# A four-layer decoder on eight cores: the geodesic unit norm on ScalarE, relative position scores added by VectorE, and a new order on all engines

## The chip, the cores and the metric

One Trainium2 chip, eight cores. The batch of 16 is split, two sequences to a core, and every core runs the same program on its own two; nothing is exchanged between cores. The metric is the device time of one execution in microseconds, that of the slowest core.

## The reference

`x` is 16 x 128 x 128 in f32, and a context of the same shape goes with it. Four pre-norm layers, each with self-attention, cross-attention and a feed-forward part, each added to `x`; attention has 16 heads of 8.

```python
# layer 0: rotary attention, retention, butterfly MLP (9 stages up, 9 down)
# layer 1: spectral filter whose constants come from the fractal dimension of
#          batch 0's first tokens, and a Golay code; masked cross-attention;
#          mixture of 8 linear experts, top 2
# layer 2: relative-position attention, cross-attention, mixture of experts
def rel_attention(x):                     # scores: AC + rel_shift(BD)
    AC = (q + u_bias) @ k.T
    BD = rel_shift((q + v_bias) @ r.T)    # row i of BD shifted by i places
    return softmax((AC + BD) * scale) @ v
# layer 3: geodesic attention, single-head cross-attention, mixture of 8 MLPs
def geodesic_attention(x):
    q, k = l2norm(q), l2norm(k)           # t / max(sqrt(sum t*t), eps), per head
    g = arccos(clip(q @ k.T))
    w = (1 + g) ** -3.2
    return normalise(w) @ v
```

## The kernel before

A core works on three *lanes*: lanes 0 and 1 are its two sequences of 128 tokens, and lane 2, the head lane, is the first 8 tokens of batch 0, which every core takes through layer 0 by itself, since layer 1's filter needs the fractal dimension of them. Tokens stand on the 128 partitions, or features after a transpose. The tiles `own` (one PSUM bank a lane) hold projections and products, the four banks `core` hold scores in groups of four heads, 128 x 512. A digit behind a name in an order (`own0`, `pT1`) is the lane.

Each engine's program is a set of Python generators: one for each lane, which goes through all layers, and side programs. A string of digits in the table `ORDER`, one for each engine, says which generator issues its next step; `interleave()` walks it. Engines run in order, so a step that waits holds all that stands behind it. The side programs of TensorE (digits 3 to 8) are the butterfly's stage products up (L1768) and down (L1775), the position table, the fractal dimension's sums, products that lift weights (L1840), and *fillers* (L1755), 128 x 128 products of which nothing is used, put where TensorE would wait. On VectorE: the mask, products across butterfly halves, copies of the down stages (L1892), the position table (L1900), the fractal chain (L1911 to L1962), bias rows. On ScalarE: copies of the up stages (L1980), two logarithm and sine steps of the fractal chain (L1991 to L1997), copies of lifted weights (L2004). On GpSimd: lifting, `rs` = (variance)^-0.5 of the layer norms (L1512, 128 x 1), key expansion. On SyncE (SP): loads at the start, and in layer 2 the skew.

*Relative scores (layer 2).* TensorE makes the position scores BD (`position_scores`, L431) in eight 128 x 512 pieces, VectorE and ScalarE copy them to `sx` and `pT` (L912, L1278), SyncE writes them to a DRAM scratch `shift` (L1720, two planes) and reads them back with a row stride that is one short, which skews them, into `dshift`, which is `sx` again (L1732). Then `added_positions` (L448) multiplies the identity with `dshift` into the score bank, `scores` (L457) adds the query-key products on top, VectorE takes the maximum of each head and subtracts it (L904, L905), TensorE transposes (`transposed_scores`, L466), and ScalarE takes the exponentials (L1284). The cross-attentions run over the same lines.

*Geodesic attention (layer 3).* ScalarE squares q and k (`unit_squares`, L1325) and copies v (L1326); VectorE sums the squares by head into `n2` and takes the maximum with 1e-24 (`unit_rows`, L1043, L1044); GpSimd takes `n2` to the power −0.5 (`unit_norms`, L1518); VectorE refines that by one Newton step (L1052 to L1055) and multiplies (L1062); TensorE transposes (L679), ScalarE copies the unit rows (`take_unit_rows`, L1330). Products of them give cosines (L476), which VectorE clips (L1069). ScalarE then takes logarithms (L1345, L1347, in two halves of 8 heads), which VectorE subtracts (L1075), then tanh and arctan (L1355, L1360), then the kernel values by Ln and Exp (L1368, L1372). ScalarE's functions come from table sets; `use_tables(name)` issues an ACT_TABLE_LOAD (L1492) when the set differs from the last. Around that stand lane 0's mixture of layer 2 (eight scaled sums L1006, gate copy L1302) and lane 1's layer 3.

The tail is layer 3's mixture of eight MLPs (L626, L638 and eight sums L1006 for each lane).

Of the kernel before, what the change touches and what calls it, by code (L numbers as in the profile page):

```python
# [24 lines left out]
HEADS = 16  # L25
# [28 lines left out]
SCALES = (2, 4, 8, 16, 32)  # L54
LANE_RANGE = range(LANES)
# [7 lines left out]
        "1230143330112401220051100101011001100110011001100",  # L63
    "sync":
        "11211000001",
    "tensor":
        "111111011111011021014311311313000012000000210434134320022222220120222222727242023420104202512071"
        "081678067077816011171080180708808110111111881018110180010100001118010088101000010101080118801880"
        "880110111110811018888088088808800000888088888808888811881111118111111111810000000010010101108011"
        "000110111111801008000088888188180010800000088111180801011001111001801018108110000081801008111011"  # L70
        "088800000800118188888188888101881810180881880108088180180101818801801110101001010100110000010000"
        "000110118888",
    "vector":
        "121102201108811111111008151800000000321218155121111512222222244422452022024225220020500000606277"
        "117777777107170777777717770101011110101000000111111110000101000111111101101111110101011011111010"
        "000000000000000110001100000111111111111110000000011111111000000111110100001000110000010110100111"
        "111101000010110101111111111110000000011001111000100011000101100100000010010101111011111000001110"
        "100110000111010010111110011111000000000000001011100000000111101",
    "scalar":
        "101111213313300100033322122220235012201550115445041015000555110110111100001010101011111011000000"  # L80
        "001111111001010001111100100001101010100011110010000111010101010001011110110010011011001100001100"
        "00100101",
# [35 lines left out]
def decoder_program(nc, dram, cols, out):  # L118

    with ExitStack() as whole:  # L120
# [47 lines left out]
        rows_copied = lane_sems("rows_copied")  # L168
# [179 lines left out]
        class TensorStages:  # L348
# [387 lines left out]
            def relative_attention(self, u):  # L736
# [7 lines left out]
                for half in range(2):  # L744
                    groups = range(half * GROUPS // 2, half * GROUPS // 2 + GROUPS // 2)
                    for g in groups:
                        yield self.added_positions(u, g)
# [1493 lines left out]
```

## Time and profile before

| | |
|---|---|
| median of 3 runs | 302.92 us (302.39 to 303.04) |
| profiled execution | 300.9 us, span 299.1 us on the slowest core |
| spans of the eight cores | 295.8 to 299.1 us |
| busy: TensorE, VectorE, ScalarE, GpSimd | 249.5 (83%), 170.0 (57%), 115.1 (38%), 50.3 us (17%) |
| granted TensorE clock, mean of the slowest core | 0.886 |

A window's row gives, for a stretch of the span, each engine's busy time and instruction count, the granted TensorE clock as a share of 2.4 GHz, and what the DMA engines did. A timeline's row is one group of an engine's instructions, with the idle time just ahead of it in brackets and what ended that. PE is TensorE, DVE VectorE, ACT ScalarE, POOL GpSimd, SP SyncE; `out<-in` names the tiles.

### The profile page before, as it was taken

Reading aid. Unit: us, or ns where it says so; the run is one execution under the profiler, and the core shown is the slowest. Engines: PE = TensorE matmul, PEld = TensorE weight load, DVE = VectorE, ACT = ScalarE, POOL = GpSimd, SP = SyncE. Lnnn points to the kernel's source line nnn. Section 1 sums busy time; section 2 is a strip of 40 time slices with the busy share of each in tenths; the row PEclk is TensorE's granted clock in tenths of the full one; section 3 lists DMA queues with packets and bytes.
Section 4 is the critical chain, followed back from the end, with each engine's and each line's share of the span. In section 5 each row is a group of like instructions: output and inputs, shape, how many; then the busy total and the mean of one; then the engine's idle time right before and its main releaser. Section 6 shows DMA issues by size and latency. Waiting matters only on the chain.

```text
span 299.1 us, 4562 instructions; the slowest of 8 cores (295.8 to 299.1 us)
## 1 busy us (share of the span) xinstructions
PE 249.5 (83%) x1770; PEld 173.8 (58%) x1770; DVE 170.0 (57%) x495; ACT 115.1 (38%) x246; POOL 50.3 (17%) x72
## 2 busy tenths in 40 slices
PE   6659899998899988999999997992831549899996
PEld 6347597675456654466446674561310138789996
DVE  2492578778356568811748777982652646543113
ACT  1113143348513142340214443330385997334230
POOL 4762020032210002010101112007035000100000
PEclk9787989999996999889999999998555556999999
DMA  6999950000000000269640000000000000000000
GB/s 184 308 346 339 334 208 5 0 1 3 0 1 2 0 2 0 45 173 256 143 88 2 1 2 0 2 1 0 0 0 1 2 0 0 2 0 2 0 2 18
DMA packets 11319, 18.52 MB, mean 62 GB/s; under 512 B 561, under 2 KB 9793, under 8 KB 10657
## 3 DMA queue, kind: packets, MB, share of 16 engines
q1 hardware_dynamic: 11298, 18.23, 20.7%
q8 instruction: 14, 0.23, 0.3%
q14 instruction: 7, 0.06, 0.1%
HBM read 14.95 MB, written 3.28 MB: 61 GB/s over the span
## 4 chain that ended last, share of the span: by engine, by line
PE 57%; DVE 18%; ACT 12%; POOL 5%; DMA 3%; issue 2%; SPq 1%; DVEq 0%; ACTq 0%
PE core L457 6%; PE own L1755 6%; PE core L466 5%; PE own L638 5%; PE core L626 5%; POOL hs L1518 4%; PE own L484 4%; DVE pT L905 4%; DVE hs L904 3%; DMA bias_rest<-in_biases 3%; PE core L431 3%; ACT L1492 3%; PE core L1768 3%; PE core L448 2%; PE core L1775 2%
## 5 line engine op out<-in xcount | busy, mean ns | idle before, releaser
L1755 PEld LDWEIGHTS own<-first 128*128 128x128 f32 x220 | 34.8, 220 | 15.1 <-issue 14.8
L1755 PE MATMUL own<-first 128*128 128x128 f32 x220 | 42.3, 318 | 0.0
L1512 POOL TENSOR_TENSOR rs<-mv,minus_half 128x1 f32<-128x1 f32 (+1 forms) x27 | 15.0, 557 | 155.9 <-DVE mv L842 155.9
L904 DVE TENSOR_REDUCE hs<-core 128x4 f32<-128x512 f32 (+1 forms) x44 | 27.9, 635 | 14.5 <-PE core L457 14.3
L466 PE MATMUL core<-first,pT 128*128 128x128 f32 x160 | 28.0, 312 | 5.8 <-DVE pT L905 5.8
L1284 ACT ACTIVATE sx<-core 128x512 f32<-128x512 f32 (+1 forms) x44 | 24.0, 560 | 20.4 <-PE core L466 19.0
L905 DVE TENSOR_TENSOR pT<-core,hs 128x512 f32<-128x512 f32 (+1 forms) x44 | 28.3, 644 | 1.2
L466 PEld LDWEIGHTS core<-first,pT 128*128 128x128 f32 x160 | 21.4, 162 | 11.2 <-DVE pT L905 9.8
L484 PE MATMUL own<-sx,v 128*32 128x128 f32 (+1 forms) x416 | 20.1, 281 | 5.4 <-DVE v L1096 5.4
L1239 ACT COPY xnT<-own 128x128 f32<-128x128 f32 (+1 forms) x24 | 6.2, 257 | 41.6 <-PE own L365 41.6
L1006 DVE SCALAR_TENSOR_TENSOR x_all<-own,gate,x_all 128x128 f32<-128x128 f32 x32 | 11.2, 349 | 18.5 <-PE own L638 17.7
L457 PE MATMUL core<-kX,qk 32*128 32x512 f32 (+1 forms) x88 | 21.5, 613 | 0.0
L484 PEld LDWEIGHTS own<-sx,v 128*32 128x32 f32 (+1 forms) x416 | 13.9, 113 | 12.7 <-DVE v L1096 7.4
L1525 POOL TENSOR_TENSOR kX<-qk,first 128x512 f32<-128x512 f32 x10 | 10.8, 1078 | 47.5 <-ACT qk L1251 43.4
L626 PE MATMUL core<-xnT,later 128*128 128x128 f32 x128 | 16.7, 276 | 0.0
L626 PEld LDWEIGHTS core<-xnT,later 128*128 128x128 f32 x128 | 15.4, 192 | 0.1
L848 DVE TENSOR_SCALAR xn<-x_all,mv,rs 128x128 f32<-128x128 f32 (+2 forms) x27 | 10.0, 369 | 7.8 <-POOL rs L1512 7.3
L679 PE MATMUL own<-first,pT 128*128 128x128 f32 x4 | 1.4, 448 | 14.8 <-DVE pT L1062 14.8
L1518 POOL TENSOR_TENSOR hs<-hs,minus_half 128x32 f32<-128x32 f32 x2 | 11.8, 5884 | 7.7 <-DVE hs L1044 7.7
L365 PE MATMUL own<-first,xn 128*128 128x128 f32 (+1 forms) x24 | 7.7, 322 | 5.9 <-DVE xn L848 4.0
L1492 ACT ACT_TABLE_LOAD x9 | 11.5, 1283 | 1.5 <-PEq L2227 0.7
L431 PE MATMUL core<-rel,qvT 32*128 32x512 f32 x32 | 11.3, 625 | 0.5 <-DVE sx L912 0.4
(266 smaller groups left out, 441.3 us busy)
## 6 DMA issues: line engine op xcount, KB each, us to landing
later<-in_later SPq DMA_DIRECT2D x1, 2404.5 KB, 21.4
later<-in_later SPq DMA_DIRECT2D x1, 2244.0 KB, 27.5
stages<-in_stages SPq DMA_DIRECT2D x2, 1024.0 KB, 13.4
later<-in_later SPq DMA_DIRECT2D x1, 2048.0 KB, 32.7
sx<-shift SPq DMA_DIRECT2D x8, 256.0 KB, 5.3
shift<-sx SPq DMA_DIRECT2D x4, 384.0 KB, 5.6
shift<-pT SPq DMA_DIRECT2D x4, 384.0 KB, 4.8
stages<-in_stages SPq DMA_DIRECT2D x2, 512.0 KB, 9.5
```

The costliest lines, as they stand in the source:

```text
L431: nc.tensor.matmul(bank(b), qvT[u][group_rows(g), later:later + SEQ], head_positions(later)[group_rows(g), :], start=True, stop=True)\
L457: nc.tensor.matmul(by_head(out, PER_GROUP), qk[u][group_rows(g), 0:n], masked_keys(u)[group_rows(g)], start=mask is None, stop=True).then_ ...
L466: last = nc.tensor.transpose(out, rows, ident)
L484: last = nc.tensor.matmul(own[u][rows:rows + 32, t * 128:t * 128 + n], v32[u][0:n, pair, 2 * b:2 * b + 2, :], sx[u][0:n, h * 128:h * 128 + ...
L626: last = nc.tensor.matmul(plane(bank(2 * u + e % 2), c), field("L3_ffn_W1")[:, a:a + 128], xnT[u][:, :], start=True, stop=True)
L904: yield from self.after(nc.vector.tensor_reduce(m, s, AX, ALU.max))
L905: nc.vector.tensor_tensor(group_heads(summed[u], g, n), s, per_head(m, n), ALU.subtract)\
L1284: nc.scalar.activation(group_heads(sx[u], g, n), group_heads(core, g, n), ACT.Exp, scale=HSCALE)\
L1492: nc.scalar.preload_act_table_set(name)
L1512: nc.gpsimd.tensor_tensor(rs[u][0:n, 1:2], mv[u][0:n, 1:2], minus_half[0:n, :], ALU.pow).then_inc(rstd_ready[u], 1)
L1518: nc.gpsimd.tensor_tensor(hs[u][:, 2 * HEADS:4 * HEADS], hs[u][:, 0:2 * HEADS], minus_half[:, :].to_broadcast([SEQ, 2 * HEADS]), ALU.pow). ...
L1755: nc.tensor.matmul(filler_out[:, 0:128], ident, ident, start=True, stop=True)
```

## The change

1. GpSimd's `unit_norms` goes. ScalarE gets one of its own after `unit_squares`: r = Ln(2^30 n2), then r = Exp(−0.5 r). VectorE's Newton step carries the factor: −0.5 becomes −0.5 · 2^30, and the last multiplication takes 2^15 with it. Its wait for the copy of v is gone.
2. `added_positions` goes from TensorE. VectorE's `relative_scores` does three operations a group: score bank plus `dshift` into `pT`, maximum, subtraction. The waits for the skewed data move to VectorE with it.
3. In five ScalarE steps `use_tables` stands ahead of the wait. The order has 13 table loads instead of 9.
4. All `ORDER` strings are new; on every engine the head lane's steps of layer 0 come first.

```diff
@@ ORDER @@
     "sync":
-        "11211000001",
+        "12101010001",
...
     "scalar":
-        "101111213313300100033322122220235012201550115445041015000555110110111100001010101011111011000000"
...
+        "213222222333233321031111201001050001144151400115100550050515511001111100000101010101111111000000"
...
@@ TensorE @@
-            def added_positions(self, u, g):
-
-                if g == 0:
-                    self.wait(bd_back[u], 32)
-                if g == GROUPS // 2:
-                    self.wait(bd_back_late[u], 32)
-                self.take_bank(g, probs_ready[u], g + 1)
-                nc.tensor.matmul(bank(g), ident, dshift[u][:, g * 512:g * 512 + 512], start=True, stop=False)
...
@@ VectorE @@
+            def relative_scores(self, u, g):
+
+                self.wait(scores_psum[u])
+                if g == 0:
+                    self.wait(bd_back[u], 32)
+                if g == GROUPS // 2:
+                    self.wait(bd_back_late[u], 32)
+                at = slice(g * 512, g * 512 + 512)
+                s, m = by_head(summed[u][:, at], PER_GROUP), hs[u][:, g * PER_GROUP:g * PER_GROUP + PER_GROUP]
+                yield from self.after(nc.vector.tensor_tensor(summed[u][:, at], bank(g), dshift[u][:, at], ALU.add))
+                yield from self.after(nc.vector.tensor_reduce(m, s, AX, ALU.max))
+                nc.vector.tensor_tensor(s, s, per_head(m, SEQ), ALU.subtract).then_inc(shift_ready[u], 1)
+                yield
...
-                self.wait(rows_copied[u])
-                nc.vector.tensor_tensor(rows(tok[u][:, 0:256]), rows(own[u][:, 0:256]), per_head(r, HDIM), ALU.mult)\
+                nc.vector.scalar_tensor_tensor(out=rows(tok[u][:, 0:256]), in0=rows(own[u][:, 0:256]),
+                                               scalar=LN_SHIFT ** 0.5, in1=per_head(r, HDIM), op0=ALU.mult, op1=ALU.mult)\
...
@@ ScalarE @@
             def exponentials(self, u, g, n=SEQ):
 
+                use_tables(EXP_LN)
                 self.wait(shifted_psum[u])
-                use_tables(EXP_LN)
...
+            def unit_norms(self, u):
+                self.seen.next(var_ready[u], 7)
+                use_tables(EXP_LN)
+                self.wait(var_ready[u])
+                n2, r = hs[u][:, 0:2 * HEADS], hs[u][:, 2 * HEADS:4 * HEADS]
+                self.link(nc.scalar.activation(r, n2, ACT.Ln, scale=LN_SHIFT))
+                nc.scalar.activation(r, r, ACT.Exp, scale=-0.5).then_inc(rstd_ready[u], 1)
+                self.seen.next(var_ready[u], 2)
...
@@ GpSimd @@
-            def unit_norms(self, u):
-
-                self.wait(var_ready[u])
-                nc.gpsimd.tensor_tensor(hs[u][:, 2 * HEADS:4 * HEADS], hs[u][:, 0:2 * HEADS],
-                                        minus_half[:, :].to_broadcast([SEQ, 2 * HEADS]), ALU.pow).then_inc(rstd_ready[u], 1)
```

What the new strings move shows in the order of each engine's instructions. Lines of the changed kernel are its own; `x2` is two in a row.

**ScalarE, start of the geodesic attention**, before, from the transposed norm of lane 1 on:

```order
L1239 COPY xnT1<-own1 128x128
L1325 ACTIVATE pT1<-own1 128x256
L1326 COPY v321<-own1 128x8x2x8
L1330 COPY qk1<-own1 128x256
L1302 COPY qk0<-own0 8x128
L1345 ACTIVATE pT1<-sx1,first 128x1024
L1347 ACTIVATE sx1<-sx1,first 128x1024
L1239 COPY xnT0<-own0 128x128
L1345 ACTIVATE pT1<-sx1,first 128x1024
L1347 ACTIVATE sx1<-sx1,first 128x1024
L1325 ACTIVATE pT0<-own0 128x256
L1326 COPY v320<-own0 128x8x2x8
```

And now:

```order
L1321 COPY v321<-own1 128x8x2x8
L1297 COPY qk0<-own0 8x128
L1328 ACTIVATE hs1<-hs1 128x32
L1329 ACTIVATE hs1<-hs1 128x32
L1334 COPY qk1<-own1 128x256
L1234 COPY xnT0<-own0 128x128
L1320 ACTIVATE pT0<-own0 128x256
L1321 COPY v320<-own0 128x8x2x8
L1328 ACTIVATE hs0<-hs0 128x32
L1329 ACTIVATE hs0<-hs0 128x32
L1349 ACTIVATE pT1<-sx1,first 128x1024
L1351 ACTIVATE sx1<-sx1,first 128x1024
```

Lane 0's gate copy (`qk0<-own0 8x128`) stood behind lane 1's unit rows (`qk1<-own1 128x256`) and now stands ahead of lane 1's norm (`hs1<-hs1`); lane 0's squares and norm stood behind lane 1's logarithms (`pT1<-sx1,first`) and now stand ahead of them.

**SyncE, the skew of layer 2**, before (`shift<-` is a write, `<-shift` a read, `sx` the first plane and `pT` the second; `in_lifted` a load of a row of weights):

```order
L1720 DMA shift_1<-sx1 64x8x192 x2
L1720 DMA shift_1<-pT1 64x8x192 x2
L1708 DMA later<-in_lifted 1x4488
L1732 DMA sx1<-shift_1 64x8x128 x4
L1720 DMA shift_0<-sx0 64x8x192 x2
L1720 DMA shift_0<-pT0 64x8x192 x2
L1732 DMA sx0<-shift_0 64x8x128 x4
```

And now:

```order
L1719 DMA shift_1<-sx1 64x8x192 x2
L1707 DMA later<-in_lifted 1x4488
L1719 DMA shift_1<-pT1 64x8x192 x2
L1719 DMA shift_0<-sx0 64x8x192 x2
L1731 DMA sx1<-shift_1 64x8x128 x2
L1719 DMA shift_0<-pT0 64x8x192 x2
L1731 DMA sx1<-shift_1 64x8x128 x2
L1731 DMA sx0<-shift_0 64x8x128 x4
```

Lane 0's two writes stood behind lane 1's four reads; now its first stands ahead of them and its second between them.

**TensorE, the filter of layer 1**, before. `own0<-w_down` is lane 0's butterfly MLP (its second half; `own0<-xnT0,up_mine` the first), `core<-first,fractal_tile` makes the filter's matrix `circ`, and `own<-xnT,circ` up to `own<-later,qk` is a lane's filter and code:

```order
L562 MATMUL own0<-w_down,pT0 128x128 x4
L373 MATMUL own0<-bias_bf,ones_bf 128x128
...
L1831 MATMUL core<-first,fractal_tile 128x128
...
L570 MATMUL own1<-xnT1,circ 128x128
L575 MATMUL own1<-attT1,later 24x128
...
L570 MATMUL own0<-xnT0,circ 128x128
L590 MATMUL own1<-circ,xnT1 128x128
L591 MATMUL own1<-later,qk1 128x128
L373 MATMUL own1<-bias_bf,ones_bf 128x128
```

And now:

```order
L1830 MATMUL core<-first,fractal_tile 128x128
...
L545 MATMUL own0<-xnT0,up_mine 128x128 x4
...
L553 MATMUL own0<-w_down,pT0 128x128 x4
L373 MATMUL own0<-bias_bf,ones_bf 128x128
L561 MATMUL own1<-xnT1,circ 128x128
...
L581 MATMUL own1<-circ,xnT1 128x128
L582 MATMUL own1<-later,qk1 128x128
...
L561 MATMUL own0<-xnT0,circ 128x128
```

Lane 0's MLP stood ahead of the filter's matrix and now stands between it and lane 1's filter; lane 0's filter began in the middle of lane 1's and now begins behind its end.

## Rows read from the trace of the kernel before

**Rows 1.** windows over the stages: window, length, busy us (x instructions) of each engine, PEclk, DMA

```profile
0.00:87.80 87.80, 74.85 (x563) 53.93 (x563) 53.51 (x166) 31.43 (x78) 24.05 (x49) 0.92 0.45 147
115.30:143.80 28.50, 27.61 (x127) 15.92 (x125) 12.15 (x34) 7.71 (x20) 3.18 (x4) 0.94 0.56 137
143.80:193.70 49.90, 45.89 (x386) 29.48 (x386) 38.47 (x88) 18.10 (x44) 6.37 (x8) 1.00 0.13 29
193.70:262.70 69.00, 41.89 (x249) 26.04 (x250) 37.29 (x115) 38.99 (x61) 14.48 (x7) 0.68 0.00 1
262.70:299.10 36.40, 33.48 (x288) 32.35 (x286) 10.88 (x46) 11.52 (x25) 0.55 (x1) 1.00 0.02 5
```

**Rows 2.** the same view, the slice from 220 to 230

```profile
220.00:230.00 10.00, 0.92 (x3) 0.29 (x2) 2.73 (x7) 6.56 (x8) 6.34 (x1) 0.50 0.00 0
```

**Rows 3.** the page's costliest groups: GpSimd's power in layer 3

```profile
L1518 POOL TENSOR_TENSOR hs<-hs,minus_half 128x32 f32<-128x32 f32 x2 | 11.8, 5884 | 7.7 <-DVE hs L1044 7.7
```

**Rows 4.** VectorE's timeline, geodesic stretch: start, us, line, operation, [idle before, releaser]

```profile
202.85 0.74 DVE L1006 SCALAR_TENSOR_TENSOR x_all<-own,gate,x_all 128x128 f32<-128x128 f32 x2
...
208.43 0.19 DVE L1052 SCALAR_TENSOR_TENSOR hs<-hs 128x32 f32<-128x32 f32 x1 [4.84 <-POOL hs L1518]
...
216.03 0.29 DVE L934 TENSOR_TENSOR x_all<-x_all,own 128x128 f32<-128x128 f32 x1 [1.18 <-PE own L612]
```

**Rows 5.** ScalarE's timeline, the same stretch

```profile
213.88 0.26 ACT L1302 COPY qk<-own 8x128 f32<-8x128 f32 x1 [3.19 <-PE own L606]
214.89 1.15 ACT L1345 ACTIVATE pT<-sx,first 128x1024 f32<-128x1024 f32 x1 [0.76 <-DVE sx L1069]
...
230.30 0.37 ACT L1330 COPY qk<-own 128x256 f32<-128x256 f32 x1 [3.71 <-PE own L679]
...
240.71 1.28 ACT L1492 ACT_TABLE_LOAD   x1
242.00 2.00 ACT L1355 ACTIVATE sx<-pT 128x1024 f32<-128x1024 f32 x2
...
249.56 2.17 ACT L1372 ACTIVATE sx<-sx 128x512 f32<-128x512 f32 x4
```

**Rows 6.** groups of ScalarE's instructions: busy, mean ns, idle before and releaser

```profile
L1492 ACT ACT_TABLE_LOAD x9 | 11.5, 1283 | 1.5 <-PEq L2227 0.7 <-PE own L554 0.7
...
L1316 ACT ACTIVATE gate<-gate 128x8 f32<-128x8 f32 x6 | 1.8, 300 | 0.8 <-DVE gate L976 0.5
```

**Rows 7.** groups of all engines, layer 2 (115.3 to 193.7)

```profile
L1755 PE MATMUL own<-first 128*128 128x128 f32 x101 | 17.6, 303 | 0.0
...
L905 DVE TENSOR_TENSOR pT<-core,hs 128x512 f32<-128x512 f32 x23 | 15.9, 690 | 0.6
...
L448 PE MATMUL core<-sx,first 128*128 128x512 f32 x16 | 7.8, 612 | 0.0
```

**Rows 8.** SyncE's queue and VectorE in layer 2, and the page's DMA issues (KB, us to landing)

```profile
132.82 2.63 SPq L1732 DMA_DIRECT2D sx<-shift  x4
...
143.81 0.69 DVE L904 TENSOR_REDUCE hs<-core 128x4 f32<-128x512 f32 x1 [3.84 <-PE core L457]
...
sx<-shift SPq DMA_DIRECT2D x8, 256.0 KB, 5.3
```

**Rows 9.** timelines of the front: stage products, the head lane's x, the sine, lane 1's filter

```profile
23.98 1.91 PE L1775 MATMUL core<-wide_in,stages 128*128 128x128 f32 x8
...
45.51 1.06 PE L1775 MATMUL core<-w_down,stages 128*128 128x128 f32 x8
...
65.54 0.28 DVE L939 TENSOR_TENSOR x_all<-x_all,own 8x128 f32<-8x128 f32 x1 [0.43 <-PE own L373]
...
74.81 0.19 ACT L1997 ACTIVATE fractal_tile<-fractal_tile 128x1 f32<-128x1 f32 x1
...
76.72 0.46 PE L570 MATMUL own<-xnT,circ 128*128 128x128 f32 x2 [0.16 <-ACT xnT L1239]
...
81.44 0.48 PE L591 MATMUL own<-later,qk 24*128 24x128 f32 x2
```

More of the change, by code:

```diff
@@ L54 @@
 SCALES = (2, 4, 8, 16, 32)
+LN_SHIFT = 2.0 ** 30
 LANE_RANGE = range(LANES)
@@ L743, in relative_attention @@
                         yield self.position_scores(u, g, later)
[L744 to L747, printed above, removed]
-                    for g in groups:
-                        yield self.scores(u, g, dshift)
-                yield self.cross_keys(u, "L2_xattn")
-                for g in range(GROUPS):
-                    yield self.transposed_scores(u, g)
-                for g in range(GROUPS):
-                    yield self.weighted_values(u, g)
-                yield self.values_transpose(u)
+                yield from self.attention(u, after_scores=lambda u, n: self.cross_keys(u, "L2_xattn"))
                 self.wait(att_ready[u])
@@ L1051, in unit_apply @@
                 n2, r, t = (hs[u][:, i * 2 * HEADS:(i + 1) * 2 * HEADS] for i in range(3))
-                yield from self.after(nc.vector.scalar_tensor_tensor(out=t, in0=n2, scalar=-0.5, in1=r,
+                yield from self.after(nc.vector.scalar_tensor_tensor(out=t, in0=n2, scalar=-0.5 * LN_SHIFT, in1=r,
                                                                      op0=ALU.mult, op1=ALU.mult))
@@ L1171, in relative_attention @@
                     yield self.take_positions(u, g)
-                yield from self.attention(u)
+                for g in range(GROUPS):
+                    yield from self.relative_scores(u, g)
                 yield from self.normalise(u)
@@ L1325, in unit_squares @@
                 nc.scalar.activation(squares[u], own[u][:, 0:256], ACT.Square).then_inc(h_ready[u], 1)
-                nc.scalar.copy(value_slots(u)[:, :, :, 0:HDIM], in_pairs(own[u][:, 256:384])).then_inc(rows_copied[u], 1)
+                nc.scalar.copy(value_slots(u)[:, :, :, 0:HDIM], in_pairs(own[u][:, 256:384]))
+            def unit_norms(self, u):
+                self.seen.next(var_ready[u], 7)
+                use_tables(EXP_LN)
+                self.wait(var_ready[u])
[3 more added lines that the diff above has]
+                self.seen.next(var_ready[u], 2)
             def take_unit_rows(self, u):
@@ L1451, in geodesic_attention @@
                 yield self.unit_squares(u)
+                yield self.unit_norms(u)
                 yield self.take_unit_rows(u)
@@ L1512, in norm @@
                 nc.gpsimd.tensor_tensor(rs[u][0:n, 1:2], mv[u][0:n, 1:2], minus_half[0:n, :], ALU.pow).then_inc(rstd_ready[u], 1)
-                self.seen.next(rstd_ready[u])
-            def unit_norms(self, u):
-                self.wait(var_ready[u])
-                nc.gpsimd.tensor_tensor(hs[u][:, 2 * HEADS:4 * HEADS], hs[u][:, 0:2 * HEADS],
-                                        minus_half[:, :].to_broadcast([SEQ, 2 * HEADS]), ALU.pow).then_inc(rstd_ready[u], 1)
                 self.seen.next(rstd_ready[u])
@@ L1634, in lane @@
                     yield p.norm(u)
-                    yield p.unit_norms(u)
+                    p.seen.next(var_ready[u])
+                    p.seen.next(rstd_ready[u])
                     yield p.norm(u)
```

36 lines of the change are left out of this document (17 added, 19 removed).

## Prediction

> **What bounds the kernel now.** I read the windows first, cut where one stage of the kernel hands over to the next [rows 1]. Up to the first cross-attention scores of layer 1 (87.8 us) TensorE is busy for 74.9 us. In layer 2 (115.3 to 193.7) it is again the busiest, but 17.6 of its 73.5 us are 101 fillers that compute nothing [rows 7]: the chain there runs through VectorE and the skew by DMA. The last 36.4 us are expert matmuls almost without a gap. The odd stretch is 193.7 to 262.7, layer 3's geodesic attention: 69.0 us in which TensorE is busy for 41.9, ScalarE for 39.0, VectorE for 37.3, GpSimd for 14.5. Nothing is full, so it is a chain of waits. The granted clock is 0.68 there, and 0.50 from 220 to 230, where TensorE worked 0.92 of 10 us [rows 2]; 0.50 is the lower of its levels, 1.2 of 2.4 GHz.
>
> The timelines of that stretch name the links. GpSimd's power over 128x32 runs twice at 5.88 us [rows 3]. On VectorE the first one ends 4.84 us of idle at 208.43; two of lane 0's eight expert sums are issued at 202.85 and the other six stand behind that wait, though they need nothing of it, so lane 0's x is finished only at 216.03 [rows 4]. Lane 0 therefore starts its own geodesic attention late, and ScalarE, which is in order, stands 3.71 us at 230.30 for lane 0's rows with lane 1's kernel values queued behind them [rows 5].
>
> **The change, part by part.** The profiled execution took 300.9 us (span 299.1 and 1.8 outside it), 2.0 under the median of 302.9. Differences are worked out on it and put on the median.
>
> *Unit norm.* Two GpSimd operations of 5.88 go. ScalarE gains two Ln and two Exp of 128x32. No row has this form; the nearest are an Exp of 128x8 at 0.30 and a copy of 128x256 at 0.37 [rows 5, 6], so 0.3 to 0.4 each, about 0.7 for the pair. The gain is not the difference of 5.2. In ScalarE's new order the copy of lane 0's gates stands ahead of lane 1's Ln, and that copy waits for VectorE's gates and a TensorE transpose; in the old order it waited 3.19 us at 213.88 [rows 5]. Lane 1's first logarithm, now at 214.89, is 21.2 us into the stretch; I take 19.0, so −2.2 (0 to −5.2). No table load stands between Ln and its neighbours: the order has none from the last cross-attention exponentials to the arctangents.
>
> *The geodesic chain behind it.* Lane 0's expert sums no longer wait behind the power, and its rows are copied before lane 1's arctangents. From lane 1's first logarithm to lane 0's last exponential ScalarE now takes 249.56 + 2.17 − 214.89 = 36.8 us. The 3.71 us wait goes, and 1.3 of what lies between the two halves of lane 1's logarithms: −5.0 (−3 to −6). From the last exponential to the first expert matmul are 262.7 − 251.7 = 11.0 us; lane 1's result is now copied ahead of lane 0's kernel values instead of behind them: −1.9 (0 to −5.5). The three make −9.1. What is late next is ScalarE itself, full for these 31.8 us.
>
> *Tables.* The order has 13 table loads instead of 9 at 1.28 [rows 6]. The new ones, 4 × 1.28 = 5.1 us, lie in the front around the butterfly MLPs and are counted there. In the geodesic stretch their number stays, and they follow busy work, so that issuing them ahead of a wait hides little. After the load at 240.71 the next activation starts at 242.00, 1.29 later [rows 5]. The Trainium skill, ScalarE: Activation LUTs, section What ACT_TABLE_LOAD costs, speaks against the change: it adds a drain of about 1.38 us to each load, 2.66 in all, so that four loads would be 10.6. On the activation that follows, the row shows no drain.
>
> *Position scores.* Sixteen matmul records of the identity, 7.8 us, leave TensorE, and eight operations of 128x512 join VectorE. The subtraction takes 0.690 there [rows 7], and I give the added operation 0.70: +5.6. TensorE's time was filled by fillers around it, so its 7.8 us are worth only what stood between the skewed data and VectorE. Lane 1's four reads are issued in 2.63 us from 132.82, the first two by about 134.1, and land 5.3 later, at 139.4; VectorE began at 143.81 [rows 8]. Now the scores can stand ready in PSUM: −4.4. But on SyncE's queue lane 0's first writes now stand ahead of lane 1's reads, and lane 0's second writes between them; if these hold the reads, the 4.4 are lost, so 0 to −4.4. From 143.8 to 193.7 VectorE is busy for 38.5 of 49.9 [rows 1]. With 5.6 more it is 44.1, and of the 11.4 idle I leave 7.8, as lane 0's data comes earlier than now: +2.0 (+5.6 with the idle time unchanged, −4 at best). Sum −2.4.
>
> *The front.* The 8-token head lane goes first on every engine. Ahead of its MLP no longer stand the two lanes' attentions, 8 × 2 × 0.69 = 11.0 us of VectorE [rows 7] and about 2 around them, so its x, ready at 65.8 [rows 9], should be ready at 53. From there the fractal chain took 9.2 us to the end of its sine, 75.0 [rows 9]; bare, that would be 62. In the new order attention groups, norms and copies of both lanes stand between its small operations, so I take 72 (62 to 75). From the sine to the first cross-attention scores there are now 87.8 − 75.0 = 12.8 us. In the new order lane 0's butterfly MLP with its own table load (1.28) comes between the filter's matrix and lane 1's filter, and lane 0's filter begins behind lane 1's instead of beside it: 81.9 − 76.7 = 5.2 more, from the filter's first matmul to the end of its last [rows 9]. So 19.3, and 72 + 19.3 = 91.3: **+3.5** (−3 to +9).
>
> *The rest of layer 1, and the tail.* The same operations in nearly the same order: 0. The tail keeps its 36.4 us, 33.5 of them TensorE [rows 1].
>
> The sum is +3.5 − 2.4 − 9.1 = −8.0. 300.9 becomes 292.9, and the median 302.9 becomes **294.9**.
>
> **The rivals.** *Slower: TensorE's clock in the front.* A stage product of eight matmuls took 1.91 us at 23.98 and 1.06 at 45.51 [rows 9]. Before, twelve of the fourteen come behind the lanes' attention; now they run from the start, between the head's 8-column matmuls, while TensorE waits for the copies out of PSUM. If it is granted 1.2 GHz for those twelve, they cost 12 × 0.85 = 10.2 more: 294.9 + 10.2 = 305.1. It decides from the point at which the first cross-attention scores come later than 91.3 + 8.0 = 99.3. For it: the early product did run at nearly half the pace. Against it: the head's chain is short, and idle time behind it can take a part. 0.12.
>
> *The unit norm's gain is given back.* Ln waits behind the gate copy and the chain behind keeps its waits, −3.5 instead of −9.1: 300.5. For it: the copy's wait of 3.19; against: lane 0's sums are free of the power. 0.14.
>
> *VectorE becomes the bound of layer 2.* Reads held by lane 0's writes (0 instead of −4.4) and idle time unchanged (+5.6 instead of +2.0): 8.0 more, 302.9, no change. For it: 38.5 of 49.9 busy; against: 11.4 us idle to take from. 0.08.
>
> *The norm isn't cheap, as the change says.* Table loads around each Ln would put 2 × 1.28 into the chain (297.5); loads that held ScalarE for twice their row would make four new ones dearer by 5.1 (300.0). The drain that the Trainium skill states in the section above would be of this kind. The order shows no such loads, and rows 5 no such hold. 0.02.
>
> *The front gains.* If the lanes' work fits around the fractal chain, 62 + 19.3 = 81.3; TensorE's 74.9 busy us leave little room below 85, so −3 instead of +3.5: 288.4. 0.10.
>
> **The numbers.** The forecast has 0.54. I call no change what lies within 0.2%, 0.6 us, about what a measurement of this kernel can tell. The slow clock gives most of the 0.12 slower; VectorE as the bound falls below, within and above: same 0.05, faster 0.83. For eight in ten the range reaches from 288.5 (the front gaining) to 303.0 (VectorE as the bound); outside are the slow clock and the far ends of the unknown costs.
>
> **What would show it.** Right: first cross-attention scores near 91; Ln and Exp under 0.4 each; lane 0's x of layer 2 finished about 12 us into the geodesic stretch instead of 22; no wait of ScalarE over 1 us between the first logarithm and the last exponential; 69.0 become 60, layer 2's 78.4 become 76. Wrong: first scores past 99 with stage products at 1.9; layer 2 longer than 78.4 with VectorE never idle; an Ln that starts later than 14 us into the stretch.

## The result, and the profile after

| | before | after |
|---|---|---|
| median (lowest to highest) | 302.98 us (302.39 to 303.33, 4 runs) | 291.61 us (289.09 to 294.12, 4 runs) |
| ratio, 95% interval | | 0.960 [0.952, 0.968] |
| spans of the eight cores, profiled execution | 295.8 to 299.1 | 282.2 to 289.2 (control) |

The changed kernel is faster by 4%. It was run once more as a control among the experiments (median 292.53, ratio 0.961), and the rows below are of that control's profiled execution: 290.98 us, span 289.2 on its slowest core, again core 2. One of the four changed runs (294.12) and two of the control's six (294.70, 295.35) fell in a slower state that the kernel before shows too; medians include such runs, and every ratio compares the other runs alone. Where a number is called the median of the cores, the same hand-overs were read in the traces of all eight, and the median of the eight times or lengths was taken.

The windows, cut at the same hand-overs as [rows 1] but with layer 2's start joined to layer 1, and with the geodesic stretch in three parts (to lane 1's first logarithm, to the last exponentials, to the first expert matmul):

```profile
0.00:87.40 87.40, 76.44 (x565) 55.86 (x565) 50.72 (x166) 36.19 (x82) 23.93 (x49) 0.90 0.47 148
87.40:145.30 57.90, 49.85 (x250) 27.30 (x249) 29.05 (x83) 15.66 (x40) 5.76 (x8) 0.77 0.24 59
145.30:196.00 50.70, 45.32 (x388) 32.31 (x389) 43.53 (x95) 18.37 (x43) 5.46 (x8) 0.93 0.18 38
196.00:213.20 17.20, 14.75 (x99) 8.73 (x96) 13.88 (x50) 5.27 (x18) 1.10 (x2) 1.00 0.00 1
213.20:244.40 31.20, 21.46 (x93) 14.03 (x94) 16.99 (x38) 30.95 (x36) 0.55 (x1) 0.51 0.00 1
244.40:253.00 8.60, 7.67 (x79) 6.28 (x79) 5.57 (x28) 2.90 (x13) 1.10 (x2) 0.98 0.00 0
```

The rest, from 253.0 to the end, is the tail. Layer 2 ends where VectorE divides lane 1's last attention, at 195.97 here; before, that operation starts at 193.46, 0.2 us ahead of the cut in [rows 1], and the table goes by it. Against the forecast's terms:

| stretch | forecast | core 2: before, after, change | median of the cores |
|---|---|---|---|
| to the first cross-attention scores | +3.5 | 87.8, 87.4, −0.4 | −1.2 |
| to VectorE's first relative group | −4.4 | 56.0, 57.9, +1.9 | −3.7 |
| rest of layer 2 | +2.0 | 49.7, 50.7, +1.0 | +3.8 |
| geodesic attention | −9.1 | 69.2, 57.0, −12.2 | −12.2 |
| tail | 0 | 36.4, 36.2, −0.2 | −0.2 |
| sum | −8.0 | 299.1, 289.2, −9.9 | |

Medians of single stretches don't add up exactly: from the first cross-attention scores to the end of layer 2, taken together, the median core takes 0.6 more (104.7 to 105.3). All of the gain is in the geodesic stretch, but for about 1 us in the front. ScalarE's timeline there:

```profile
206.18 0.25 ACT L1297 COPY qk<-own 8x128 f32<-8x128 f32 x1
206.84 0.23 ACT L1328 ACTIVATE hs<-hs 128x32 f32<-128x32 f32 x1 [0.41 <-DVE hs L1038]
207.10 0.23 ACT L1329 ACTIVATE hs<-hs 128x32 f32<-128x32 f32 x1
209.20 0.37 ACT L1334 COPY qk<-own 128x256 f32<-128x256 f32 x1 [1.87 <-PE own L670]
...
213.20 1.15 ACT L1349 ACTIVATE pT<-sx,first 128x1024 f32<-128x1024 f32 x1 [0.80 <-DVE sx L1063]
...
218.02 1.28 ACT L1497 ACT_TABLE_LOAD   x1
219.32 2.00 ACT L1359 ACTIVATE sx<-pT 128x1024 f32<-128x1024 f32 x2
...
242.25 2.17 ACT L1376 ACTIVATE sx<-sx 128x512 f32<-128x512 f32 x4
```

Ln and Exp take 0.23 each, where GpSimd's power took 5.88 [rows 3]. From the first logarithm at 213.20 to the last exponential's end at 244.42 ScalarE waits for nothing, and it is busy for 30.95 of 31.20 us: the 3.71 at 230.30 [rows 5] is gone. Lane 0's x, on VectorE, ends 11.4 us into the stretch instead of 22.9 [rows 4]; seven of its eight sums are done when the norm's input is, and none waits for the norm any more:

```profile
205.06 1.12 DVE L1000 SCALAR_TENSOR_TENSOR x_all<-core,gate,x_all 128x128 f32<-128x128 f32 x3
...
207.09 0.29 DVE L928 TENSOR_TENSOR x_all<-x_all,own 128x128 f32<-128x128 f32 x1
207.44 0.19 DVE L1046 SCALAR_TENSOR_TENSOR hs<-hs 128x32 f32<-128x32 f32 x1
```

In the front, the head lane's x (VectorE) and the end of the sine (ScalarE), ended at 65.8 and 75.0 before [rows 9] and end at 52.1 and 68.3 now:

```profile
51.80 0.27 DVE L933 TENSOR_TENSOR x_all<-x_all,own 8x128 f32<-8x128 f32 x1
...
68.10 0.19 ACT L1996 ACTIVATE fractal_tile<-fractal_tile 128x1 f32<-128x1 f32 x1
```

The stage products, all of one line (ns least, median and most, first and last start), are quick: forty-eight at a median of 275 ns, and only the first eight slower.

```profile
L1774 PE MATMUL core<-w_down,stages x48: 274/275/377, 24.1 to 36.4; 128*128 128x128 f32 x48
L1774 PE MATMUL core<-wide_in,stages x8: 274/421/579, 21.4 to 23.0; 128*128 128x128 f32 x8
```

Layer 2 is the stretch that changed its character. VectorE's start of the relative groups, then SyncE's queue ahead of it:

```profile
145.34 0.69 DVE L904 TENSOR_TENSOR pT<-core,sx 128x512 f32<-128x512 f32 x1 [5.68 <-DMA sx<-shift]
...
147.40 0.68 DVE L904 TENSOR_TENSOR pT<-core,sx 128x512 f32<-128x512 f32 x1
```

```profile
135.77 1.25 SPq L1719 DMA_DIRECT2D shift<-sx  x2
137.12 3.41 SPq L1731 DMA_DIRECT2D sx<-shift  x2
140.63 1.27 SPq L1719 DMA_DIRECT2D shift<-pT  x2
```

VectorE now waits for the skewed data itself, 5.68 us, and a group of three operations takes 2.06 us from one start to the next. TensorE stands meanwhile. Its first transposes, on core 0 and on core 2:

```profile
138.31 1.12 PE L457 MATMUL core<-first,pT 128*128 128x128 f32 x4 [7.00 <-DVE pT L906]
...
147.54 1.12 PE L457 MATMUL core<-first,pT 128*128 128x128 f32 x4 [4.60 <-DVE pT L906]
```

On the other seven cores than core 2 that wait is 6.9 to 7.4 us. And the cores of this one execution differ. The whole of layers 1 and 2 from the first cross-attention scores (the three rows are cores 0, 2 and 5):

```profile
85.20:191.10 105.90, 90.28 (x638) 58.09 (x638) 72.82 (x178) 34.07 (x83) 11.19 (x15) 0.89 0.21 51
...
87.40:196.00 108.60, 95.17 (x638) 59.60 (x638) 72.58 (x178) 34.02 (x83) 11.22 (x15) 0.84 0.21 49
...
87.30:189.80 102.50, 85.78 (x638) 55.70 (x638) 72.47 (x178) 34.11 (x83) 11.19 (x15) 0.95 0.22 52
```

The same 638 matmuls, and 102.5 us at a mean clock of 0.95 against 108.6 at 0.84. With two levels, 1.0 and 0.5, that is (1 − 0.95) / 0.5 of 102.5, about 10 us, and about 35 us at the lower one. Before, core 2 had about 11 us of it (0.95 over 105.7). In layer 2 by line (busy, mean ns):

```profile
L431 PE MATMUL core<-rel,qvT 32*128 32x512 f32 x32 | 16.7, 1103 | 0.0
...
L1754 PE MATMUL own<-first 128*128 128x128 f32 x72 | 14.1, 329 | 0.0
```

There are 72 fillers where there were 101 [rows 7]. On core 2 the granted clock falls to 0.50 at about 118, behind a stretch (108 to 116) in which TensorE was busy for 6.4 of 8 us, and the position scores then take 1103 ns each instead of 625; so the skew's writes are late, and VectorE's first group, at 135.9 to 139.7 on the other cores, comes at 145.34. Why core 2 fell there isn't shown: core 5, busy for 6.3 us in the same 8, kept 1.00 until about 124. And the late group is not all that makes it the slowest core: core 7, whose group came at 139.7, took 55.6 us from there to the end of layer 2 against 50.6 on core 2, and ended at 288.5.

### The profile page after: what moved, and what is told of

The parts are those of the page before. It is cut to its first block, busy times and chain, and to the rows that moved or that the text cites. A ratio compares the mean times of both kernels' runs of the same rounds, so it can differ in the third digit from the quotient of the medians.

```text
span 292.3 us, 4544 instructions; the slowest of 8 cores (282.6 to 292.3 us)
## 1 busy us (share of the span) xinstructions
PE 248.2 (85%) x1754; PEld 177.9 (61%) x1754; DVE 169.6 (58%) x503; ACT 121.0 (41%) x254; POOL 38.6 (13%) x70
## 4 chain that ended last, share of the span: by engine, by line
PE 54%; ACT 17%; DVE 15%; DMA 6%; SPq 4%; issue 2%; POOL 1%; DVEq 0%; ACTq 0%
PE core L448 6%; PE own L1754 5%; PE own L629 5%; PE core L617 5%; PE core L457 5%; PE core L431 4%; ACT L1497 4%; PE own L475 4%; DMA bias_rest<-in_biases 3%; DVE pT L885 3%; PE core L1774 3%; PE core L1767 3%; DVE hs L884 3%; DMA sx<-shift 2%; DVE x_all L1000 2%
## 5 line engine op out<-in xcount | busy, mean ns | idle before, releaser
L1754 PEld LDWEIGHTS own<-first 128*128 128x128 f32 x220 | 36.7, 235 | 13.1 <-issue 12.2
L1754 PE MATMUL own<-first 128*128 128x128 f32 x220 | 43.2, 330 | 0.0
L1517 POOL TENSOR_TENSOR rs<-mv,minus_half 128x1 f32<-128x1 f32 (+1 forms) x27 | 15.7, 582 | 162.2 <-DVE mv L822 162.2
L884 DVE TENSOR_REDUCE hs<-core 128x4 f32<-128x512 f32 (+1 forms) x36 | 22.4, 623 | 10.3 <-PE core L448 10.3
L448 PE MATMUL core<-kX,qk 32*128 32x512 f32 (+1 forms) x88 | 24.0, 640 | 0.2
L885 DVE TENSOR_TENSOR pT<-core,hs 128x512 f32<-128x512 f32 (+1 forms) x36 | 22.6, 629 | 0.9
L1000 DVE SCALAR_TENSOR_TENSOR x_all<-own,gate,x_all 128x128 f32<-128x128 f32 x32 | 11.2, 349 | 15.4 <-PE own L629 14.5
L828 DVE TENSOR_SCALAR xn<-x_all,mv,rs 128x128 f32<-128x128 f32 (+2 forms) x27 | 9.2, 344 | 8.5 <-POOL rs L1517 7.8
L431 PE MATMUL core<-rel,qvT 32*128 32x512 f32 x32 | 13.7, 901 | 0.0
L365 PEld LDWEIGHTS own<-first,xn 128*128 128x128 f32 (+1 forms) x24 | 3.7, 156 | 12.6 <-issue 5.0
L904 DVE TENSOR_TENSOR pT<-core,sx 128x512 f32<-128x512 f32 x8 | 5.5, 685 | 8.8 <-DMA sx<-shift 8.4
```

Source lines behind the costliest of these rows:

```text
L431: nc.tensor.matmul(bank(b), qvT[u][group_rows(g), later:later + SEQ], head_positions(later)[group_rows(g), :], start=True, stop=True)\
L448: nc.tensor.matmul(by_head(out, PER_GROUP), qk[u][group_rows(g), 0:n], masked_keys(u)[group_rows(g)], start=mask is None, stop=True).then_ ...
L884: yield from self.after(nc.vector.tensor_reduce(m, s, AX, ALU.max))
L885: nc.vector.tensor_tensor(group_heads(summed[u], g, n), s, per_head(m, n), ALU.subtract)\
L1000: return nc.vector.scalar_tensor_tensor(out=self.x[u], in0=y, scalar=gate[u][:, e:e + 1], in1=self.x[u], op0=ALU.mult, op1=ALU.add)
L1517: nc.gpsimd.tensor_tensor(rs[u][0:n, 1:2], mv[u][0:n, 1:2], minus_half[0:n, :], ALU.pow).then_inc(rstd_ready[u], 1)
```

## The experiments

**The unit norm, back on GpSimd in the new order.**

```diff
@@ changed kernel, ScalarE and GpSimd @@
-                self.link(nc.scalar.activation(r, n2, ACT.Ln, scale=LN_SHIFT))
-                nc.scalar.activation(r, r, ACT.Exp, scale=-0.5).then_inc(rstd_ready[u], 1)
+                nc.gpsimd.tensor_tensor(hs[u][:, 2 * HEADS:4 * HEADS], hs[u][:, 0:2 * HEADS],
+                                        minus_half[:, :].to_broadcast([SEQ, 2 * HEADS]), ALU.pow).then_inc(rstd_ready[u], 1)
```

> The changed kernel with its new order, but the unit norm back on GpSimd as a power, behind the layer norm of the same lane. Theory (the power's own time is what the geodesic stretch loses): two powers of 5.9 us come back, lane 1's fully on the chain, lane 0's half hidden behind lane 1's logarithms: about 5 us slower than the changed kernel, 296 to 298. Rival (the new order on VectorE and ScalarE makes the gain, whoever takes the norm): within 1 us of 291.6.

302.71 us, ratio 0.994 [0.990, 0.999]. The geodesic stretch is 66.2 us as the median of the cores, 9.3 more than with Ln and Exp. ScalarE's timeline and then GpSimd's, on the slowest core:

```profile
208.50 0.25 ACT L1298 COPY qk<-own 8x128 f32<-8x128 f32 x1
216.72 0.37 ACT L1326 COPY qk<-own 128x256 f32<-128x256 f32 x1 [7.97 <-PE own L671]
...
222.39 1.15 ACT L1341 ACTIVATE pT<-sx,first 128x1024 f32<-128x1024 f32 x1 [2.79 <-DVE sx L1064]
```

```profile
209.21 5.43 POOL L1514 TENSOR_TENSOR hs<-hs,minus_half 128x32 f32<-128x32 f32 x1 [3.40 <-DVE hs L1039]
```

ScalarE stands 7.97 us for lane 1's unit rows, and then 2.79 for lane 1's clipped cosines. The theory had the direction and about half the size; the rival, that the order makes the gain by itself, falls.

**The unit norm alone, in the old order.**

```diff
@@ kernel before @@
+                self.link(nc.scalar.activation(r, n2, ACT.Ln, scale=LN_SHIFT))
+                nc.scalar.activation(r, r, ACT.Exp, scale=-0.5).then_inc(rstd_ready[u], 1)
...
-                nc.gpsimd.tensor_tensor(hs[u][:, 2 * HEADS:4 * HEADS], hs[u][:, 0:2 * HEADS],
-                                        minus_half[:, :].to_broadcast([SEQ, 2 * HEADS]), ALU.pow).then_inc(rstd_ready[u], 1)
```

> The kernel before with nothing but the unit norm on ScalarE (Ln and Exp right behind each lane's squares, all other instructions in the old order). Theory: each lane's wait for the power falls from 5.9 to about 0.8 us, lane 0's expert sums and its rows move up with it, and the 3.7 us wait of ScalarE goes: about 7 us of the 12 that the geodesic stretch gained, 296. Rival (the order makes the gain): 301 or more.

294.56 us, ratio 0.969 [0.961, 0.978]. The window of the geodesic stretch on its slowest core, and two rows of ScalarE in it:

```profile
195.90:256.80 60.90, 40.31 (x249) 24.84 (x249) 37.24 (x115) 39.92 (x66) 2.71 (x5) 0.72 0.00 1
```

```profile
210.77 0.26 ACT L1302 COPY qk<-own 8x128 f32<-8x128 f32 x1 [2.80 <-PE own L606]
211.78 1.15 ACT L1354 ACTIVATE pT<-sx,first 128x1024 f32<-128x1024 f32 x1 [0.75 <-DVE sx L1069]
```

As the median of the cores it is 60.4, so 8.8 less than before. Both ways round the norm is worth about 9 us there (8.8 and 9.3), and the new order another 3.0 to 3.4. The first logarithm comes 15.4 us into the stretch (median of the cores; 21.4 before, 17.2 with the whole change), so up to there the new order gives 1.8 of the norm's 6.0 back: on VectorE lane 0's attention now stands ahead of lane 1's x, which is finished 1.4 us later in the stretch (slowest cores). Behind it the norm is worth 2.8 and the order 5.2.

**ScalarE's copy of lane 0's gates behind lane 1's norm.** The forecast took it for what holds the Ln.

```diff
@@ ORDER, scalar @@
-        "001111110010110001010110100000111110000111101000010110110001101100101011110101001101100110101000"
+        "001111110010110001010110100000111110000111101000010111010001101100101011110101001101100110101000"
```

> The changed kernel with ScalarE's copy of lane 0's gates moved behind lane 1's Ln and Exp (one step moved, nothing else). Theory of the prediction (that copy holds lane 1's Ln): in the changed kernel lane 1's first logarithm comes 17.3 us after its attention of the expert part; without the copy ahead, lane 1's rows and logarithms come 1 to 3 us earlier, but lane 0's expert sum ends later by the same, and as ScalarE is full from there on the gain stays: 1 to 2 us faster, 290 to 291. Rival (the copy is ready before the Ln is, nothing is held): unchanged, 291 to 293.

294.87 us, ratio 0.972 [0.967, 0.977], some 3 us slower than the control. ScalarE on the slowest core:

```profile
208.25 0.23 ACT L1328 ACTIVATE hs<-hs 128x32 f32<-128x32 f32 x1 [0.55 <-DVE hs L1038]
...
208.65 0.24 ACT L1297 COPY qk<-own 8x128 f32<-8x128 f32 x1
211.66 0.37 ACT L1334 COPY qk<-own 128x256 f32<-128x256 f32 x1 [2.77 <-PE own L670]
```

The Ln still waits for VectorE, 0.55 us, and starts 1.09 us behind the squares in both kernels: the gate copy held nothing. With the copy later, lane 0's last sum on VectorE waits 1.06 us for it, with lane 1's Newton step behind it; lane 1's unit rows wait 2.77 for TensorE instead of 1.87, and the stretch is 58.0 instead of 57.0 (medians of the cores). The other 2 us of the difference aren't in the stretch, and the run doesn't place them.

**The add on VectorE alone, in the old order.**

```diff
@@ kernel before @@
-                        yield self.added_positions(u, g)
...
+                for g in range(GROUPS):
+                    yield from self.relative_scores(u, g)
```

> The kernel before with nothing but the skewed positions added by VectorE (three operations a group) and without the identity matmuls; all else in the old order, lane 1's reads ahead of lane 0's writes. Theory (terms of the prediction): VectorE's first group comes 3 to 4 us sooner after lane 1's reads (4.4 less what the order keeps); eight operations of 0.7 add 2 to 5.6 us on the way from there to lane 1's attention of the expert part; sum -2 to +2, 301 to 305. Rival (the addition on VectorE is the loss of layer 2): 5 us slower or more, 308.

312.37 us, ratio 1.029 [1.025, 1.033]: the rival was right. TensorE's first transposes on the slowest core, and the windows of that core, layers 1 and 2 together and then the slice from 165 to 175:

```profile
149.76 1.11 PE L457 MATMUL core<-first,pT 128*128 128x128 f32 x4 [1.39 <-DVE pT L906]
151.80 1.11 PE L457 MATMUL core<-first,pT 128*128 128x128 f32 x4 [0.93 <-DVE pT L906]
153.85 1.12 PE L457 MATMUL core<-first,pT 128*128 128x128 f32 x4 [0.93 <-DVE pT L906]
```

```profile
87.60:205.70 118.10, 103.50 (x660) 66.09 (x659) 74.88 (x179) 33.26 (x82) 11.17 (x15) 0.81 0.19 45
...
165.00:175.00 10.00, 9.18 (x36) 4.89 (x40) 6.89 (x12) 2.14 (x6) 0.00 (x0) 0.50 0.01 2
```

The transposes come every 2.05 us, the pace of VectorE's three operations, and TensorE waits for each. Its clock is at 0.50 afterwards, even from 165 to 175, where it is busy for 9.2 of 10 us. From VectorE's first group to the end of layer 2 it is 60.2 instead of 49.5 us, and the way to that group is only 1.6 us shorter (medians of the cores). By itself this edit costs 9 us.

**The add back on TensorE, in the new order**, an identity matmul ahead of each group's scores.

```diff
@@ changed kernel @@
+                    yield self.added_positions(u, g)
+                    yield self.scores(u, g, dshift)
...
-                for g in range(GROUPS):
-                    yield from self.relative_scores(u, g)
```

> The changed kernel in its new order, but the skewed positions are added by TensorE's identity matmuls again (one in front of each group's scores) and VectorE has two operations a group. Theory (layer 2 is longer by the lower clock behind TensorE's wait, 3.8 us, and by some 2 us of VectorE): TensorE still waits for the skew, so the clock stays low, VectorE saves 5.6 us of which 2 count, and the identity matmuls at the lower clock cost 3 on the way to the first group: within 2 us of the changed kernel. Rival (VectorE's added operations bound layer 2): 5 us faster, 286.

305.71 us, ratio 1.006 [1.003, 1.009], 13 us above the control; both expectations missed. TensorE's first identity matmuls and layer 2 behind the first group, on the slowest core (of a profiled execution of 308.8 us, above the median):

```profile
144.81 2.07 PE L448 MATMUL core<-sx,first 128*128 128x512 f32 x2 [6.24 <-DMA sx<-shift]
```

```profile
148.90:213.80 64.90, 62.72 (x411) 37.43 (x412) 37.77 (x86) 18.64 (x44) 7.46 (x9) 0.87 0.09 17
```

In this order TensorE waits itself for the skewed data, 6.24 us, with everything behind it, and is then full. So order and edit belong together: the old order loses by the edit, the new order loses without it. That holds for this place of the identity matmuls; no other was tried in the new order.

**Sixteen more fillers in TensorE's wait for the skew.**

```diff
@@ changed kernel @@
-FIRST_FILLERS, FILLERS = 50, 110
+FIRST_FILLERS, FILLERS = 50, 126
...
-        "808880101888111111110880880000000011118118881881000111111088800888018811011000008801181810880100"
+        "808880101888111111110880880000000011118188888888888888881888188100011111108880088801881101100000"
```

> The changed kernel with 16 more filler steps (32 matmul records, some 7 us at full clock) on TensorE between lane 1's keys of layer 2's cross-attention and its first transposed scores, where TensorE stands 7 to 8 us for VectorE and the skewed data. Theory (layer 2 became longer because TensorE idles there and works on at the lower clock): low clock in layer 2 falls from a median of 22 us to under 10, the way from the first relative group to lane 1's attention of the expert part from 55.7 to about 50, total about 286. Rival (VectorE's eight added operations are what made layer 2 longer): the clock rises, the time stays within 1 us of 291.6. Third: the fillers outlast the wait and cost 1 to 3 us.

290.90 us, ratio 0.962 [0.957, 0.967], not to be told from the control. From the first cross-attention scores to the end of layer 2 the time at the lower clock falls from 22 to 10 us as the median of the cores, and the stretch takes 103.6 us, against 105.3 in the control's profiled execution and 107.7 in the first one. So the clock was higher in that execution; that the fillers return time isn't shown, as two executions of the changed kernel itself lie 2.4 us apart.

**The old order of SyncE's queue.**

```diff
@@ ORDER, sync @@
-        "12101010001",
+        "11211000001",
```

> The changed kernel with the old order of SyncE's queue alone: lane 1's reads ahead of lane 0's writes again. Theory (lane 0's first writes hold lane 1's reads): lane 1's reads are issued 2 to 3 us earlier, VectorE's first relative group 2 us earlier, TensorE's gap of 7 to 8 us becomes 5 to 6; lane 0's skew comes later, behind lane 1's four groups of 2.05 us, which hide it: 1 to 2 us faster, 290. Rival: lane 0's data is late instead and gives it back, within 0.5 us; or the reads wait for lane 1's own writes to land (5.2 us) and not for lane 0's, nothing moves.

290.92 us, ratio 0.960 [0.955, 0.964]: no difference. Lane 1's first reads are issued at 130.6 instead of 130.9 and VectorE starts 1.5 us earlier, but lane 0's first reads go out at 142.7 instead of 139.9, and the gain is gone by the end of layer 2 (192.5 against 191.6; medians of the cores). So the rival was right, and lane 0's writes ahead of the reads cost nothing that counts.

**Both together**, the old queue and fourteen fillers.

```diff
@@ changed kernel @@
-        "12101010001",
+        "11211000001",
...
-FIRST_FILLERS, FILLERS = 50, 110
+FIRST_FILLERS, FILLERS = 50, 124
```

> The changed kernel with both cures of layer 2: SyncE's old order (reads first, group 1.4 us sooner but given back when tried alone) and 14 more filler steps in TensorE's gap (low clock 22 to 10 us, way to lane 1's attention 3.8 us shorter when tried alone). Theory: the two add up, 2 to 4 us faster than the changed kernel, 288 to 290. Rival: with the reads sooner the fillers outlast the wait, within 1 us of it.

290.94 us, ratio 0.961 [0.957, 0.965]: again the same. In its profiled execution the median core spends 18 us at the lower clock from the first cross-attention scores to the end of layer 2, and takes 106.4 us for it, so the higher clock of the sixteen fillers didn't come with these.

**The table loads back behind the waits.**

```diff
@@ changed kernel, ScalarE, five steps @@
-                use_tables(EXP_LN)
                 self.wait(shifted_psum[u])
+                use_tables(EXP_LN)
```

> The changed kernel with use_tables behind the waits again in the five steps; order and norm stay. Theory: loads in the geodesic stretch follow busy work, so nothing changes there; in the front a load that waited for its data costs up to 1.28 us each on ScalarE, of which little is on the chain: 0 to 1 us slower, 291.6 to 292.6. Rival (the early loads are worth their time wherever the order made new switches): 3 us or more slower.

295.87 us, ratio 0.974 [0.970, 0.979], against the control's [0.955, 0.967]: the rival was right. ScalarE in the front of core 2, here and then in the changed kernel:

```profile
53.39 1.28 ACT L1497 ACT_TABLE_LOAD   x1 [0.95 <-PE core L457]
54.68 1.09 ACT L1279 ACTIVATE sx<-core 128x512 f32<-128x512 f32 x2
...
63.95 1.28 ACT L1497 ACT_TABLE_LOAD   x1 [1.35 <-PE own L545]
65.25 1.14 ACT L1304 ACTIVATE pT<-own,up_bias 128x128 f32<-128x128 f32 x4
```

```profile
51.82 1.28 ACT L1497 ACT_TABLE_LOAD   x1
53.11 1.09 ACT L1279 ACTIVATE sx<-core 128x512 f32<-128x512 f32 x2
...
61.05 1.28 ACT L1497 ACT_TABLE_LOAD   x1
62.40 1.15 ACT L1304 ACTIVATE pT<-own,up_bias 128x128 f32<-128x128 f32 x4
```

Here each load follows a wait for TensorE, and the activation behind it comes 1.57 and then 2.85 us later than in the changed kernel, where the load runs while TensorE makes the data. The next load of the kind, ahead of lane 0's MLP, makes it 4.12. The sine is 3.1 us later and the first cross-attention scores come at 90.6 instead of 86.3 (medians of the cores). The geodesic stretch keeps its 57 us.

**The table loads alone, in the old order**, the same edit on the kernel before.

```diff
@@ kernel before, ScalarE, five steps @@
+                use_tables(EXP_LN)
                 self.wait(shifted_psum[u])
-                use_tables(EXP_LN)
```

> The kernel before with nothing but use_tables ahead of the waits in five steps; 9 loads, old order. In the new order that edit was worth 3 to 4 us (in the front and at the first cross-attention). Theory: the old order has fewer switches in the front; the head lane's GELU load (1.28 us behind a 0.67 us wait) and the load ahead of the cross-attention's exponentials come off: 1 to 2 us faster, 301 to 302. Rival: nothing, 302 to 303.5.

302.63 us, ratio 0.997 [0.994, 0.999]: 1 us, and at most 2 by the interval, and the first cross-attention scores stay at 87.8. The edit pays its 4 us only in the order with 13 loads.

**The front's order alone**, the new strings up to layer 1's first cross-attention on the kernel before.

```diff
@@ kernel before, ORDER, scalar @@
-        "101111213313300100033322122220235012201550115445041015000555110110111100001010101011111011000000"
+        "213222222333233321031111201001050001144151400115100550050555110110111100001010101011111011000000"
```

> The kernel before with nothing but the changed kernel's order up to the first cross-attention of layer 1 (head lane first); the rest in the old order. Theory, from the profile of the changed kernel (first cross-attention scores at 86.7 instead of 87.5, median of the cores): about 1 us faster, 302. Rival, the prediction's term: 3.5 us slower, 306. What happens to the granted clock of the front is open: 17 us of low clock in five of eight cores there in the changed kernel, 10 to 17 before.

313.98 us, ratio 1.037 [1.031, 1.043]; both expectations missed. The head lane's x is ready at 51.7, as in the change (51.8), but the first cross-attention scores only at 94.4 (medians of the cores). The splice puts every front step ahead of all others and keeps the loads behind the waits, so it isn't the change's front. It doesn't tell what the order alone is worth.

**The changed kernel again**, the control.

> The changed kernel itself, as the measure for the other kernels of this call: 291.6, within 289 to 294, with some 22 us of low clock in layer 2 (median of the cores) that differ from core to core and run to run.

292.53 us, ratio 0.961 [0.955, 0.967].

## Why the prediction was right or wrong

The forecast was 294.9 in a range from 288.5 to 303.0, and faster; 291.6 lies in the range, 3.3 below the forecast. Term by term it is less good than that: one term was too small, one too pessimistic, one too hopeful, and they made up for each other in part, so how close the total came is partly luck.

1. **The chain of waits in the geodesic stretch** was read rightly, and mis-sized: −12.2 instead of −9.1. It is the main cause: the norm alone gives a ratio of 0.969, the whole change 0.961, so about 9 of 12 us. Lane 0's sums free of the power, no wait of ScalarE from the first logarithm to the last exponentials, ScalarE full behind it: all as forecast, −5.6 for −5.0 there and −2.4 for −1.9 after it (the norm made 2.8 of the 5.6, the order the rest). Ln and Exp took 0.23 each, less than the 0.3 to 0.4 taken from the nearest rows.
2. **The step that failed in it is the gate copy.** The forecast let it hold lane 1's Ln and so gave −2.2 to the first logarithm. It measured −4.2 (21.4 to 17.2), and with the copy behind the norm the stretch grew by 1.0. The copy's old wait of 3.19 [rows 5] came of TensorE's order: the transpose of the gates, at 213.47, stood behind lane 1's first cosines, at 211.46, which need the unit rows. In the old order with the cheap norm it still waits 2.80, and the first logarithm is earlier all the same.
3. **The tables edit was costed at nothing; this step failed.** That it hides little was argued from the geodesic stretch, and there it holds: 57 us with and without. But the new loads are in the front, where waits stand ahead of the exponentials and the MLP. With the loads behind the waits the first scores come at 90.6, close to the 91.3 forecast for the front; and its two steps come out as well, the sine at 71.1 for 72 and 19.5 us behind it for 19.3 (medians of the cores); so what the forecast had worked out was, in size, the front without this edit. It returns 4.3 us, and the front measured −1.2 (−0.4 on core 2) where +3.5 was forecast.
4. **The drain did not come.** After the loads at 218.02 in the geodesic stretch and at 51.82 and 61.05 in the front, the next activation starts 1.29 to 1.35 us later, that is, as the load ends; and the load at 218.02 starts as the copy ahead of it ends, at 218.00. The Trainium skill, ScalarE: Activation LUTs, section What ACT_TABLE_LOAD costs, adds 1.38 us of drain and comes to 2.66 for a switch; this trace doesn't agree, and the measurement decides.
5. **Layer 2** was forecast at −2.4 and came at +0.6 on the median core and at +1.9 + 1.0 = +2.9 on core 2. VectorE's first group did come earlier, by 3.7 on the median core for the 4.4 forecast; that the early scores gave this isn't shown, since the edit in the old order gave 1.6. The reads are held a little by lane 0's writes (1.5), which comes back later. The term that failed is the +2.0 for VectorE, +3.8 on the median core: of 5.6 us of new operations the forecast let 3.6 vanish in its idle time. In a relative group TensorE waits for VectorE, so they are on the path; the old order with the add alone shows the pace, 2.05 us a group, and loses 10.7 us there, more than the 5.6 of the operations. The lower clock comes on top, from 11 to 35 us on core 2 and from 8 to 22 on the median core. How much of the stretch is the operations and how much the clock isn't settled. In the control, 25 us more of the lower clock (core 2 against core 5) go with 6.1 us more time; by that rate the median core's 14 us would be some 3 us, an estimate.
6. **The rivals.** The slow clock in the front did not come: the stage products ran at 275 ns. VectorE as the bound of layer 2 came in part, in layer 2 alone, and could not outweigh the norm. The unit norm's gain was not given back. The front's gain, given 0.10, is nearest to what the front did, by another cause than the one named.

What stays open: what the front's order is worth without the early loads; how layer 2's loss divides between VectorE's operations and the clock; and whether fillers in TensorE's wait return any time.

## What to carry to other kernels

Where an in-order engine waits for a slow operation, count what is queued behind it that doesn't need it: two power operations of 5.9 us were worth about 9 us, since another lane's sums stood behind the first. A table load belongs ahead of the wait for its data wherever the engine would stand there anyway, and was worth nothing in the geodesic stretch, where it follows busy work. Work moved from a full engine to one with idle time is only hidden if nobody waits for that engine in between; look at the pace from group to group, not at the busy share, and try the edit in the order that it was made for.

## What was not expected of the hardware

In one execution of one program, cores took from 102.5 to 108.6 us for the same 638 matmuls, with the granted clock at a mean of 0.95 to 0.84. Before, the same stretch took 101.8 to 105.7, so part of this is not new. On core 0 the clock fell to 0.50 at 133, in TensorE's wait of 7 us (131.3 to 138.3), and stayed there until 150, while TensorE worked in the gaps that VectorE left; on core 5 it fell at 137.4, in the same wait, and was back at 1.00 from 145, six us behind VectorE's first group. That the runs lie further apart for it isn't shown: the kernel before, run 17 times beside the control, already lay between 300.9 and 304.6 us. And a position-score matmul at the lower level took 1103 ns on core 2, where it took 618 on five of the other cores.
